# Linear attention: the product of keys and values as one 64-column product per head, two heads in the two halves of the array's columns

## What was changed

Each pair's matmul becomes two, one per head: 64 key features against 64 value columns and the column of ones, placed in the left or the right half of the array's columns, so that the results fall on the upper and the lower 64 partitions. The column of ones moves between the two heads' values, where both can take it as a neighbour. ScalarE's copy of the values leaves that column free, its copy of the sums becomes six copies of 64 partitions that take the diagonal blocks alone, and VectorE reads the sums of both heads from one column.

```diff
@@ -794,6 +794,7 @@
         va_flat = va[:].rearrange("p j q c -> p (j q c)")
+        va_heads = bass.AP(va[:].tensor, va[:].offset, [va[:].ap[0], [PW, 2 * NP_], [LD + 1, 2], [1, LD]])
@@ -1057,9 +1058,12 @@
             for p in range(NP_):
                 bank, at = NUM[p]
-                last = nc.tensor.matmul(ps[:, bank, at:at + PW], kf[:, j % 2, p * P:(p + 1) * P], va[:, j % 2, p, :],
-                                        start=(j == 0 and p % 3 == 0),
-                                        stop=(j == NJ - 1 and (p % 3 == 2 or p == NP_ - 1)))
+                for a in range(2):
+
+                    f, c = p * P + LD * a, LD * a
+                    last = nc.tensor.matmul(ps[LD * a:LD * a + LD, bank, at + c:at + c + LD + 1], kf[:, j % 2, f:f + LD],
+                                            va[:, j % 2, p, c:c + LD + 1], start=(j == 0 and p % 3 == 0),
+                                            stop=(j == NJ - 1 and (p % 3 == 2 or p == NP_ - 1)), tile_position=(0, LD * a))
             last.then_inc(kv_psum, 1)
@@ -1132,8 +1136,8 @@
-                    nc.scalar.copy(va[:, j % 2, 4 * h:4 * h + 4, 0:P],
-                                   ps[:, RING + h, :].rearrange("p (q c) -> p q c", c=P)).then_inc(ring_evac_act, 1)
+                    nc.scalar.copy(va_heads[:, 8 * (j % 2) + 4 * h:8 * (j % 2) + 4 * h + 4, :, :],
+                                   ps[:, RING + h, :].rearrange("p (q a c) -> p q a c", a=2, c=LD)).then_inc(ring_evac_act, 1)
@@ -1149,8 +1153,10 @@
             for bank in range(3):
                 m = min(3, NP_ - 3 * bank)
-                last = nc.scalar.copy(kvf[:, 3 * bank:3 * bank + m, :],
-                                      ps[:, KVB + bank, 0:m * PW].rearrange("p (q c) -> p q c", c=PW)[:, :, 0:P])
+                for a in range(2):
+                    r, c = slice(LD * a, LD * a + LD), LD * a
+                    last = nc.scalar.copy(kvf[r, 3 * bank:3 * bank + m, c:c + LD],
+                                          ps[r, KVB + bank, 0:m * PW].rearrange("p (q c) -> p q c", c=PW)[:, :, c + a:c + a + LD])
             last.then_inc(kv_evac, 1)
@@ -1346,7 +1352,7 @@
-                sums = ps[:, KVB + bank, 0:m * PW].rearrange("p (q c) -> p q c", c=PW)[:, :, P:P + 1]
+                sums = ps[:, KVB + bank, 0:m * PW].rearrange("p (q c) -> p q c", c=PW)[:, :, LD:LD + 1]
@@ -1699,7 +1705,7 @@
-            nc.gpsimd.memset(va[:, :, :, P:PW].rearrange("p j q c -> p (j q) c"), 1.0).then_inc(ones_ready, 1)
+            nc.gpsimd.memset(va[:, :, :, LD:LD + 1].rearrange("p j q c -> p (j q) c"), 1.0).then_inc(ones_ready, 1)
```

## The program it belongs to

```python
def _feature_map(t, proj):
    return jax.nn.relu(jnp.einsum('bhnd,df->bhnf', t, proj)) + EPS
...
qf = _feature_map(q, proj)
kf = _feature_map(k, proj)
kv = jnp.einsum('bhnf,bhnd->bhfd', kf, v)
k_sum = kf.sum(axis=-2)
num = jnp.einsum('bhnf,bhfd->bhnd', qf, kv)
den = jnp.einsum('bhnf,bhf->bhn', qf, k_sum) + EPS
out = num / den[..., None]
out = out.transpose(0, 2, 1, 3).reshape(b, n, INNER)
return out @ Wo + bo
...
x = x + _L0_attn_ref(xn, ...) + _L0_ffn_ref(xn, ...)
```

## Where the time went without the edit

| | us |
|---|---|
| median of 3 runs | 1731.2 (1729.87 to 1733.3) |
| the profiled execution, its time | 1732.83 |
| the profiled execution, its span | 1731.1 |
| TensorE matmul busy | 1561.7 (90%) |
| TensorE weight load busy | 1302.6 (75%) |
| VectorE busy | 885.3 (51%) |
| ScalarE busy | 594.5 (34%) |
| GpSimd busy | 499.2 (29%) |

### Profiler output for the unedited kernel

How to read it: one execution, slowest core, us unless ns; L and a number is a source line. 1 busy time by engine, 2 the same in 40 slices (tenths; PEclk the granted TensorE clock), 3 DMA queues, 4 the chain that set the end, 5 groups by cost and what they waited for, 6 DMA issues and landing times. The chain is left out here.

```text
span 1731.1 us, 28226 instructions
## 1 busy us (share of the span) xinstructions
PE 1561.7 (90%) x10024; PEld 1302.6 (75%) x10024; DVE 885.3 (51%) x1890; ACT 594.5 (34%) x1220; POOL 499.2 (29%) x375
## 2 busy tenths in 40 slices
PE   2589999989999779999999999976599999999997
PEld 1477777867776567878878788865488888888886
DVE  6575676665664265464564554565233333333332
ACT  0014443434445333242333332311133333333333
POOL 4322213112200042342443432301133333333332
PEclk9689999999999879999999999996799999999999
DMA  2553254243250134343343442010682222222221
GB/s 68 105 106 82 54 89 103 52 83 95 51 91 14 63 108 127 111 128 107 131 116 109 142 107 49 18 25 13 237 257 38 39 38 38 39 39 38 38 37 25
DMA packets 96240, 138.84 MB, mean 80 GB/s; under 512 B 10880, under 2 KB 61824, under 8 KB 96112
## 3 DMA queue, kind: packets, MB, share of 16 engines
q1 hardware_dynamic: 76720, 106.89, 22.9%
q0 software_dynamic: 19392, 30.16, 10.1%
HBM read 79.18 MB, written 57.28 MB: 79 GB/s over the span
## 5 line engine op out<-in xcount | busy, mean ns | idle before, releaser
L1863 PE MATMUL ps<-W,xT 128*128 x1206 | 319.0, 400 | 8.5 <-DMA W<-w_scratch 8.5
L533 DVE TENSOR_REDUCE negm<-ps 128x1 f32<-128x512 f32 (+3 forms) x384 | 220.5, 598 | 111.8 <-PE ps L361 110.2
L455 ACT ACTIVATE prob<-ps 128x512 f32<-128x512 f32 x320 | 189.3, 600 | 226.0 <-PE ps L388 223.0
L1863 PEld LDWEIGHTS ps<-W,xT 128*128 128x128 f32 x1206 | 214.7, 190 | 43.6 <-issue 8.9
L1959 DVE TENSOR_TENSOR h<-sl,ps 128x256 f32<-128x256 f32 x201 | 84.6, 421 | 284.8 <-ACT sl L1929 284.8
L1838 POOL DMA_INDIRECT out<-yo,qs x67 | 106.2, 1586 | 308.6 <-ACT yo L1941 292.9
L358 PE MATMUL ps<-kp,qs 128*128 128x512 f32 (+3 forms) x512 | 166.1, 370 | 27.2 <-DMA kp<-qk_scratch 15.8
L1929 ACT ACTIVATE sl<-ps 128x256 f32<-128x256 f32 x201 | 77.0, 383 | 250.5 <-PE ps L1863 250.5
L358 PEld LDWEIGHTS ps<-kp,qs 128*128 128x128 f32 x512 | 93.4, 198 | 84.8 <-issue 49.4
L382 PE MATMUL ps<-qs,kp 128*128 128x512 f32 (+3 forms) x512 | 137.6, 332 | 1.5 <-DMA qs<-negT 1.5
L78 PE MATMUL ps<-W,hT 128*128 x402 | 129.9, 323 | 0.1
(11 more groups left out here) (260 smaller groups left out, 3557.2 us busy)
## 6 DMA issues: line engine op xcount, KB each, us to landing
W<-w_scratch SPq DMA_DIRECT2D x72, 256.0 KB, 5.8
qk_scratch<-qk SPq DMA_DIRECT2D x24, 512.0 KB, 2.8
qs<-qk_scratch SPq DMA_DIRECT2D x96, 128.0 KB
rt<-in_L_ffn_w SPq DMA_DIRECT2D x24, 384.0 KB, 4.6
w_scratch<-whi SPq DMA_DIRECT2D x24, 384.0 KB, 2.6
w_scratch<-wlo SPq DMA_DIRECT2D x24, 384.0 KB, 2.9
kp<-qk_scratch SPq DMA_DIRECT2D x96, 64.0 KB
x_sb<-in_L_attn_x POOLq DMA_DIRECT2D x8, 512.0 KB, 6.2
```

Of the source, the lines that this page charges most:

```text
L455: nc.scalar.activation(o, w, ACT.Exp, scale=HD ** -0.5).then_inc(exp_done, 1)
L533: nc.vector.tensor_reduce(dst, src, AX, ALU.max, negate=True).then_inc(max_evac, 1)
L1863: last = nc.tensor.matmul(ps[:, HB + s % 3, :], l, r, start=(n == 0), stop=(n == 5))
```

## Timing with the edit

New time over old: 0.9968, so close to no change.

The changed kernel takes 1725.9 us (median of 15 runs, 1721.9 to 1730.9) against 1731.2 us (15 runs, 1728.4 to 1739.6): ratio 0.9968, 95% interval 0.9957 to 0.9979, so 4 to 7 us are gained. The time lies within the forecast range, near its upper end; of the forecast gain of 21 us a quarter came. The profiled execution's span is 1724.3 us, its time 1725.94 us.

A forecast was written before the change was run, and what follows sets the result against it. TensorE was taken to bound the kernel where the change acts. Of 30 us at most from the blocks, losses of 4 us (GpSimd), 2 us (routing) and 3 us (eviction) leave about 21 us: 1710 us, range 1699 to 1729.

The forecast's parts named there:

- TensorE bounds this stretch: From 740 to 1240 us TensorE waits rarely, and the product of keys and values queues with no idle time ahead.
- The loss at the waits, estimated at 4 us: A batch's first block precedes a transpose already waiting for GpSimd, in about half of the batches: 4 us lost there.
- The halves of the array run side by side: Weight loads and matmuls of the two 64-column tiles overlap: two tiles at 58 to 62 ns, as the denominators' product suggests.
- The block's gain, 0.95 us of it and 30 us in all: Keys-and-values product: 30 to 32 us in place of 62.4, so 30 us at most, nearly 0.95 us per block of 32.
- The longer eviction, 3 us of waits at the transposes behind it: ScalarE's six half-height copies grow from 1.35 to 2.0 us; short waits at the transposes behind, some 3 us in all.
- The last batch, 2 us lost to VectorE's routing: In the last batch, the blocks behind the gate wait for VectorE's routing: 2 us.

## Review

### Why the prediction was right in direction and wrong in size

The change gains 5.3 us (1725.9 against 1731.2) where 21 us were forecast. Two steps of the forecast failed. The blocks (one token tile's product each, 32 in all) gave back 16.4 us, where 30 were counted. And some 11 of these 16.4 us did not reach the end of the kernel, where the forecast counted 9 us for all losses, 4 of them at waits for GpSimd. The main cause of that loss is a chain of transfers that the forecast did not have: in each of the first six batches four units split the experts' weights, and TensorE's next work waits for them in two ways. With these units all moved into the seventh batch, in the old and in the new kernel, the change makes each period of batches two to six shorter by 2.1 us, the whole gain of its four blocks; with the units in their places the same five periods together were 4.7 us longer after the change. (The kernels with the units moved take 1857.1 and 1875.4 us. These 18.3 us are more than the blocks can give, and part of them arose behind the last block, where the code is the same.)

- *TensorE bounds this stretch.* Not at the transposes of the next batch's residual sum. TensorE had short waits before, among them four of 0.8 to 2.5 us for GpSimd there. They were taken as the loss at one block in half of the batches. They rather showed a second chain as long as TensorE's own: output's store, load of `xb`, two weight units, store of the residual sum `r`, GpSimd's normalisation. In its five passages it took 30.5 to 33.6 us before the change and 30.5 to 34.0 us after it (32.1 and 32.4 in the mean), while TensorE was ready for the transposes 31.1 us behind its first transfer before, and 30.1 us after. Two of a batch's four blocks stand in this stretch, so their gain became idle time.
- *The loss at the waits, estimated at 4 us.* This term failed. TensorE's idle time between the first and the last block grew from 16.3 to 25.5 us, of which 6.7 us for GpSimd's normalisation at the transposes (5.4 to 12.1). Behind three waits of 2.4 to 3.9 us it ran at 1.2 in place of 2.4 GHz for 13.7 us, against 3.4 us before; that cost up to 4.2 us more. Together this is 13 us of the 16 in these two executions. How much of it is the change's own varies: with the old product and only the copies changed, one execution had 17.1 us at the lower clock in the same stretch.
- *The way in which the chain acts.* With only the store of `r` moved ahead of the last two weight units, the waits for GpSimd went, the old kernel took 1726.2 us and the new one 1718.3, so the change gained 7.9 us, which is not clearly more than without the move. A part was then held by ScalarE: in one passage it stood 5.9 us before a weight unit whose data hadn't landed and copied the values late, and TensorE waited 6.7 us for such copies in all (2.5 us in the old kernel). Moving all the units cut both arms.
- *The halves of the array run side by side.* Right, and in its size too. In the middle of a block the matmuls of the two halves start 7 ns apart, the next pair starts 52 ns behind the second of them, and so pairs follow each other every 58 ns: 29 ns per record, where 29 to 31 were forecast. Eight loads of 32 columns that fit into 0.16 us were good evidence for it.
- *The block's gain, 0.95 us of it and 30 us in all.* Mis-sized: 0.51 us and 16.4 us. One part is the pace before: busy time over count gave 122 ns a record (one weight load with its matmul), 1.95 us a block, but this holds the tail of the last matmul's pipeline in every block; from start to start it was 112 ns. From a block's first record to its last it took 1.68 us before and 0.93 us after, so 0.75 us were there to gain (the second pair is slow: it starts 108 ns behind the first). The other part is the way into the halves and out of them, for which the forecast had no term. Behind a long matmul on the whole array the first record starts 0.32 us later in place of 0.23, and from the last record on, the next two matmuls of the whole array start about 0.13 us later than they did before; the first of them follows the last record by 0.15 us, where it was 0.03 us in most blocks before. Some 0.2 us a block go there. By the Trainium skill, TensorEngine Tiling (Array Packing), Key Properties, changing the tiling mode drains the engine; these traces agree in so far as the first 64-column load isn't pulled ahead: it starts 0.32 us behind the start of the last whole-array matmul in 25 of 32 blocks, where the old 128-column load started within 0.01 us of it.
- *The longer eviction, 3 us of waits at the transposes behind it.* Not so: six copies took 1.77 us (forecast 2.0, before 1.35), and the transposes show no idle time. With the old product, the copies and the layout alone gave 1730.9 us, a ratio of 1.0007 with an interval from 0.9997 to 1.0017.
- *The last batch, 2 us lost to VectorE's routing.* Less: from its first block to its last 37.6 us, against 38.8, so 1.1 us came of the 1.5 that three blocks had to give.

With one product per head in the second and third token tile alone, which stand outside the chain's stretch, the kernel took 1729.0 us, ratio 1.0002 (0.9988 to 1.0016), where 8 us were expected. The chain explains that only in part: in the profiled execution one long wait of 3.9 us, with the half clock around its end, took more than three periods had gained. Why blocks outside the chain's stretch gave nothing by themselves stays open, and what decides in which batch such a wait falls isn't shown.

### What to carry to other kernels

Where an engine is busy nine tenths of the time and still has a few short waits for the same transfer, a second chain can already be about as long: follow it from its first transfer to its last, and set its length beside the engine's own path, before a gain on that engine is counted at its full price. Idle time can cost more than its own length: behind three of the waits here the clock was at its lower level for 3.4 to 6.8 us. A single profile shows such waits but not their mean, so the time of many runs decides what they cost. The pace of a pipelined group is read from start to start, not as busy time over count, and a switch of the array's tiling costs something at both ends of each group.

### What the runs showed of the hardware that was not expected

- Two column tiles of 64 issue in pairs: matmuls 7 ns apart, pairs 58 ns from start to start, each matmul with an fp32 load of 64 columns and 65 moving columns. The loads too start 7 ns apart, and a pair of them takes 58 ns where the whole array's loads of 128 columns followed each other every 112, so the two do not go one after the other at that price. The Trainium skill, TensorEngine Tiling (Array Packing), Key Properties, says that different tiles can load weights and multiply in parallel; the traces agree.
- The switch between the whole array and its halves cost about 0.09 us on the way in and 0.13 us on the way out of each block.
- The same kernel code ahead of the change spent between 68 and 85 us at the lower clock from execution to execution, and the first block began between 637 and 645 us; single spans can't be compared to better than some 7 us here.
- With the weight units out of the way, five periods of a batch agree to 0.03 us (63.13 to 63.16); with them, the same five spread over 5 us (64.8 to 70.0). So in this stretch the scatter came with the weight units.
